# A different order of projection products, scores and state products in seven attention units of an eight-core kernel

### Which function is being tuned?

```python
xn = layernorm(x)                                 # x: 8 x 2048 x 1024
q, k, v = (xn @ W.T for W in (Wq, Wk, Wv))         # per head
qf, kf = softplus(q) + 1e-6, softplus(k) + 1e-6
def step((kv, z), (qt, kt, vt)):                   # scan over the 2048 positions
    kv = kv + outer(kt, vt); z = z + kt
    return (kv, z), (qt @ kv) / (qt @ z + 1e-6)
s = attention_out @ Wo.T
h = layernorm(xn) * gamma + beta
y = silu(h @ dequant(fc1) + b1)
g = silu(xn + 0.5 * (y @ dequant(fc2) + b2))
out = x + s * g
```

### Which lines change?

In a unit whose place 0 has no V tile and that has a next unit (3, 4, 12, 20, 28, 29 and 30), the second half of the next Q product moves from behind the scores to ahead of them, and the first half of the next K product moves from behind the state products to ahead of them. No product, buffer or semaphore is added or dropped, and the other engines' programs are untouched.

```diff
             for u in range(NU):
                 nu = u + 1
+                whole = nu < NU and 0 not in VT[u]
                 if nu < NU:
                     proj_q(nu, 0)
                 else:
                     wo_mm(0, 0, 12)
+                if whole:
+                    proj_q(nu, 1)
                 if 0 in VT[u]:
                     proj_v(*VT[u][0])
                 scores(u)
                 if 1 in VT[u]:
                     proj_v(*VT[u][1])
-                if nu < NU:
+                if nu == NU:
+                    wo_mm(0, 12, 24)
+                elif not whole:
                     proj_q(nu, 1)
+                if whole:
+                    next_k(nu, 0, 12)
+                    state_steps(u)
                 else:
-                    wo_mm(0, 12, 24)
-                state_steps(u)
-                next_k(nu, 0, 12)
+                    state_steps(u)
+                    next_k(nu, 0, 12)
```

### Where does the old version spend its time?

The page is one execution under the profiler, slowest core; times in us unless marked ns, Lnnn a source line. Parts: engine busy times, 40 slices in busy tenths (PEclk is TensorE's granted clock), DMA queues, the critical chain, the costliest instruction groups (busy, mean ns, idle before and its releaser), DMA issues.

```text
span 2087.8 us, 36111 instructions; the slowest of 8 cores (2074.8 to 2087.8 us)
## 1 busy us (share of the span) xinstructions
PE 2024.1 (97%) x11141; PEld 1087.1 (52%) x11141; DVE 1332.4 (64%) x2231; ACT 639.0 (31%) x954; POOL 943.5 (45%) x780
## 2 busy tenths in 40 slices
PE   5999999999999999989999999999999999999996
PEld 4766676676776644434444444444444444444443
DVE  6645445445444365847777777777577776767767
ACT  4434334334343233422222222221322122121213
POOL 1038768768678100023544545442534434332346
PEclk9999999999999999999999999999999999999998
DMA  5339989879886769584545444444965545432326
GB/s 175 97 103 226 237 196 247 206 213 227 220 225 195 209 187 266 183 272 125 179 142 179 133 164 154 143 158 120 284 207 151 178 128 185 146 126 82 119 74 196
DMA packets 168264, 368.28 MB, mean 176 GB/s; under 512 B 13920, under 2 KB 92560, under 8 KB 166544
## 3 DMA queue, kind: packets, MB, share of 16 engines
q1 hardware_dynamic: 154832, 334.53, 55.4%
q10 hardware_dynamic: 13248, 31.46, 4.9%
HBM read 263.16 MB, written 102.79 MB: 175 GB/s over the span
## 4 chain that ended last, share of the span: by engine, by line
PE 84%; DMA 6%; DVE 3%; ACT 2%; issue 2%; POOL 1%; DVEq 1%; POOLq 1%; ACTq 0%; SPq 0%
PE PS L1775 21%; PE PS L1776 21%; PE PS L1777 21%; PE PS L1781 14%; DMA RW<-xt 3%; PE PS L1891 2%; PE PS L1846 2%; DMA r_sc<-RW 1%; PE PS L1868 1%; PE PS L1887 1%; DMA RW<-wk 1%; PE PS L1854 1%; PE PS L1956 1%; ACT RH L1590 1%; DMA RW<-w_sc 1%
## 5 line engine op out<-in xcount | busy, mean ns | idle before, releaser
L1309 DVE TENSOR_TENSOR RX<-PS,RX 128x512 f32<-128x512 f32 x912 | 586.5, 685 | 195.7 <-PE PS L1777 191.7
L928 POOL TENSOR_TENSOR RW<-RW 128x512 bf16<-128x512 f32 x221 | 254.9, 1160 | 756.9 <-ACT RW L1706 753.9
L1781 PE MATMUL PS<-RX,RW 128*128 128x512 bf16 x1536 | 347.2, 379 | 2.7 <-ACT RH L1551 2.7
L1775 PE MATMUL PS<-RH,RW 128*128 128x512 bf16 x896 | 340.3, 380 | 9.5 <-DMA RW<-w_sc 9.5
L1776 PE MATMUL PS<-RH,RW 128*128 128x512 bf16 x896 | 340.3, 380 | 0.0
L1777 PE MATMUL PS<-RH,RW 128*128 128x512 bf16 x896 | 340.1, 380 | 0.0
L1775 PE MATMUL PS<-RW,RX 128*128 128x512 bf16 x732 | 277.3, 379 | 1.4 <-POOL RW L928 0.7
L1777 PE MATMUL PS<-RW,RX 128*128 128x512 bf16 x732 | 277.4, 379 | 0.0
L1776 PE MATMUL PS<-RW,RX 128*128 128x512 bf16 x732 | 277.4, 379 | 0.0
L1781 PEld LDWEIGHTS PS<-RX,RW 128*128 128x128 bf16 x1536 | 151.6, 99 | 166.3 <-issue 3.6
L1689 ACT ACTIVATE RW<-RW,b1s 128x512 f32<-128x512 f32 x128 | 92.3, 721 | 472.7 <-DVE RW L1389 469.4
(11 more groups left out here) (132 smaller groups left out, 2788.4 us busy)
## 6 DMA issues: line engine op xcount, KB each, us to landing
RW<-w_sc SPq DMA_DIRECT2D x32, 1792.0 KB, 10.4
RX<-w_sc SPq DMA_DIRECT2D x173, 256.0 KB, 4.3
w_sc<-RH SPq DMA_DIRECT2D x28, 896.0 KB, 5.0
w_sc<-RW SPq DMA_DIRECT2D x24, 896.0 KB, 6.5
RW<-fq SPq DMA_DIRECT2D x39, 512.0 KB, 11.4
RW<-fs SPq DMA_DIRECT2D x39, 512.0 KB, 13.4
RH<-fq SPq DMA_DIRECT2D x25, 512.0 KB, 6.8
RH<-fs SPq DMA_DIRECT2D x25, 512.0 KB, 8.2
```

Of the source, the lines that this page charges most:

```text
L928: gpsimd.tensor_tensor(y_at(g, j, 1), yt(q[o]), y_at(g, j, 0), ALU.subtract).then_inc(yop, 1)
L1309: vector.tensor_tensor(z, src, z, ALU.add).then_inc(zev, 1)
L1775: tensor.matmul(out, lh, rh_, start=start, stop=False)
L1781: return tensor.matmul(out, ll if i == 2 else lh, rl if i == 1 else rh_, start=start and i == 0, stop=stop and i == 2)
```

### How long did it take before?

| what | value |
|---|---|
| median of 3 runs | 2089.39 us (2088.63 to 2412.57) |
| the profiled execution: its own time, and its span | 2089.51 us, 2087.8 us |
| spans of the eight cores | 2074.8 to 2087.8 us |
| busy share of TensorE (PE), VectorE (DVE), ScalarE (ACT), GpSimd (POOL) | 97%, 64%, 31%, 45% |
| TensorE's share of the chain that ended last | 84% |
| attention units in the span | scores from 56.8 to 718.1 us |
| mean granted clock of TensorE, slowest core | 0.994 of full speed |

### What was predicted before the run?

TensorE was taken to bound the attention units, so only idle time counted: 14.9 us added less about 10.5 us removed gave 4.4 us slower, 2093.8 us, within a range of 2088.5 to 2098 us.

### What happened to the run time?

The kernel needs nearly the same time, 0.45% more.

| | before | after |
|---|---|---|
| median of 6 runs each | 2089.66 us | 2099.28 us |
| ratio after / before | | 1.0045, 95% interval 1.0027 to 1.0062 |
| span of the profiled execution | 2087.8 us | 2096.5 us |
| first to last transposes of results (line 1903), slowest core | 80.5 to 730.0: 649.5 us | 83.0 to 741.0: 658.0 us |
| the same stretch, mean of the 8 cores (lowest, highest) | 648.9 us (647.1, 650.1) | 659.5 us (657.4, 661.2) |

The account below looks back on a forecast made before the run.

Parts of the forecast that it names:

- The scores' waits of 8.8 us: TensorE's idle time before the scores, waiting for the K softplus in eight places; about 8.5 us was to go.
- Unit 28's wait of 0.99 us: Wait of unit 28's final transposes; a delay ahead of them was to swallow it.
- unit 29's slow scores: Unit 29's scores ran in 2.08 us after its long wait, about 1 us more than elsewhere; that was to go.
- New waits of about 2.2 us in six units and 1.7 in unit 3: Outputs straight behind the state products were to wait for VectorE's state additions, 14.9 us together.
- The wait of the state products for the K copy: State products wait for the K copy; this was to stay covered by 2.6 us, as before.
- 14.9 less 10.5 is 4.4 us: New waits at the outputs less idle time removed at scores and transposes: 4.4 us slower, 2093.8 us.
- Slower by over 2%: Case where new idle times hold the granted clock down for tens of microseconds, 2135 us; chance 0.01.
- the 3.03 us wait: Longest wait at the scores, in unit 29; said to have cost about 1 us through a lowered clock.
- the far end of the range: The low-clock case at 2135 us, slower by over 2%, given chance 0.01.

### Why the prediction missed

The main cause of the outcome: taking 12 matmuls of the next K product from between the state products and the outputs laid VectorE's state additions bare. TensorE waited 2.1 us for them in each unit (1.8 in unit 3), 14.6 us in all, and this idle time let its clock drop to half, which cost about another 6.8 us. The gain at the scores, 8.5 us, did not make up for it. That the K half is the cause is shown: moved alone it made the kernel slower by 0.89% (0.71 to 1.06) and attention 16.6 us longer; the Q half moved alone left the kernel's time as it was (ratio 0.9991) and attention 2.1 us shorter.

Point by point:

- *The scores' waits of 8.8 us nearly all go, say 8.5.* Right: 0.3 us is left.
- *Unit 28's wait of 0.99 us and unit 29's slow scores go too.* Right: the wait is gone, and the scores of unit 29 took 1.16 us and not 2.08.
- *New waits of about 2.2 us in six units and 1.7 in unit 3, 14.9 us together.* Right: 2.1, 1.8, and 14.6 us.
- *The wait of the state products for the K copy stays covered by 2.6 us.* Right. In the kernel with the Q half alone moved, where nothing stands between the transposes of K and the state products, it came to 7.8 us in seven units.
- *The change is worth only the idle time taken away less the idle time made: 14.9 less 10.5 is 4.4 us.* Here it failed: the sum has no term for the half clock behind the new waits. The waits alone did come out so: 14.6 new, less 8.5 at the scores, 1.0 at the transposes and 0.4 at V tiles, is 4.7 us. But a wait cost more than its own length. Per core 13.7 us of attention ran at half clock after the change, 3.8 before; the difference of 9.8 us, at half speed, costs 4.9 us. 4.7 and 4.9 make 9.6 of the 10.6 us by which attention grew; about 1 us of it stays unexplained. It lies in the seven changed units, 0.33 us at the most in one; the same account leaves 1.3 to 2.0 us in the other kernels measured.
- *Slower by over 2% would take tens of microseconds at low clock; the 3.03 us wait cost about 1 us of that kind.* The term had been seen, in the doubled duration of unit 29's scores, and was kept for the far end of the range when it belonged in the sum. The new waits were to be about seven tenths as long as one that had already cost something. At the prediction's own price of about 1 us a wait, an estimate from unit 29's scores, seven of them would have put the forecast at about 2101 us, against the 2099.28 measured. That it comes so near is partly luck: in truth four waits in seven had a stretch at half clock, and such a stretch of 3.4 us costs about 1.7.

That the half clock comes from the idle time, and not from chance or from the new order, is shown by the kernel in which 18 matmuls that nobody reads were laid into the wait: the outputs started as late as before, the half clock was gone in all eight cores, and attention fell from 659.5 to 652.7 us. (These are traces of two series of runs, in which the units that the change leaves alone agree.) A glossary entry of the Trainium skill, page "TensorE: Matmul & The Clock Gate", section "Terms", puts the penalty of a lowered clock at the throttled time times one minus the granted ratio; with 13.7 us at half clock that is an estimate of 6.8 us, and the trace agrees: 659.5 - 652.7 = 6.8 us. The Trainium skill's same page, section "A second HAM failure mode: psum-queue depth-cycling", says of another kernel that frequent short idle times between groups of matmuls made the clock swing between half and full; here the trace agrees, with waits of 1.8 and 2.1 us.

### What carries over to other kernels?

Between two steps of one engine that are joined through another engine, the work laid in between is cover, and each such gap has a price: before work is moved out of one gap into another, read from the timeline how long the other engine takes in each. Here the scores waited up to 1.6 us in most units with one Q half ahead of them, the state products 1.1 us with nothing ahead, and the outputs 2.1 us with nothing ahead, while 12 matmuls bring 2.6 us; with the K half split six and six, all three gaps were nearly covered, with the shortest attention of all orders run (645.6 us), though the whole kernel was not clearly faster than the one before (ratio 0.9987, interval 0.9975 to 1.0000). Where a trace shows half clock behind a wait, count a new wait of such a length as its length plus a stretch at half clock, with the chance at which the traces show it: here 1.7 us in about every second wait of 1.8 or 2.1 us.

### What did the runs show of the hardware?

- The granted clock fell behind the waits of 1.8 and 2.1 us, but not each time: 32 stretches in 56 such waits (eight cores, seven units) after the change, 26 of 56 with the K half alone moved. The same unit has it in one core and not in another. Seven waits of 1.1 us a core (the Q half alone moved), seven of 0.8 us (the K half split six and six), and the waits of up to 1.6 us at the scores before, had none. The wait of 3.03 us before had one in seven of eight cores. The length of a wait alone does not decide it: with the K half alone moved, six cores waited 1.8 to 1.9 us at the scores of unit 29, and none had half clock behind that, while the 1.8 us at the outputs of unit 3 had it in four of eight cores.
- More waiting did not bring more half clock: the kernel with the K half alone moved waited longer in sum than the changed one (14.6 us at the outputs and 4.9 to 7.7 us at the scores) and had 11.1 us of it per core against 13.7.
- Matmuls whose results nobody reads cost nothing in a wait of known length and kept the clock up: 18 of 256 columns took 2.13 us in the place of a wait of 2.12 us, and gave back 6.8 us over seven units.
